# A four-layer graph network: four PSUM banks for the first layer's pair products, and a row of shifts added by VectorE instead of TensorE

## The edit

In `scatter_by_source` the pair product goes to bank 4 + n % 4 instead of 4 + n % 2, and waits for ScalarE's copy of the pair four before it instead of two. `node_product` loses its parameter `row` and the matmul of one partition that added it; in the last layer's two calls VectorE adds the row of shifts in the operation that copies the product from PSUM. In the second call it multiplied by a mask there; this now is a second operation on the sums, behind a semaphore.

```diff
@@ -512,13 +512,13 @@
     return nc.gpsimd.tensor_tensor(rows, group_of(sources[0], group), group_of(sources[1], group), ALU.add)
 
 
-def node_product(nc, m, sources, weight, put, row=None):
+def node_product(nc, m, sources, weight, put):
 
 
 
 
     with ExitStack() as ctx:
-        s = sems(nc, "brought", "turned", "columns", "product", "put")
+        s = sems(nc, "brought", "turned", "columns", "product", "put", "partial")
         block = ctx.enter_context(nc.Block())
 
         @block.gpsimd
@@ -554,10 +554,7 @@
                     pe.wait_ge(s["columns"], after(g, b + 1))
                     for q in range(lo, hi):
                         to = m.psum[4 + n * 2 + b][:, (q - lo) * P:(q - lo + 1) * P]
-                        last = nc.tensor.matmul(to, m.turned[n][:, q * P:(q + 1) * P], weight[:, :],
-                                                start=True, stop=row is None)
-                        if row is not None:
-                            last = nc.tensor.matmul(to, m.ones[0:1, :], row[0:1, :], start=False, stop=True)
+                        last = nc.tensor.matmul(to, m.turned[n][:, q * P:(q + 1) * P], weight[:, :], start=True, stop=True)
                     last.then_inc(s["product"], 1)
 
             pe.sem_inc(s["columns"], 4)
@@ -584,7 +581,7 @@
                 g = 2 * i + n
                 for b, (lo, hi) in enumerate(BANKS):
                     dve.wait_ge(s["product"], after(g, b + 1))
-                    put(g, lo, hi, m.psum[4 + n * 2 + b][:, 0:(hi - lo) * P]
+                    put(dve, s["partial"], g, b, m.psum[4 + n * 2 + b][:, 0:(hi - lo) * P]
                         .rearrange("p (b f) -> p b f", f=D)).then_inc(s["put"], 1)
 
             in_pairs(dve, GROUPS, body)
@@ -592,7 +589,31 @@
 
 def put_rows(nc, to):
 
-    return lambda g, lo, hi, rows: nc.vector.tensor_copy(group_of(to, g, lo, hi), rows)
+    return lambda dve, partial, g, b, rows: nc.vector.tensor_copy(group_of(to, g, *BANKS[b]), rows)
+
+
+def row_over(m, b):
+
+    lo, hi = BANKS[b]
+    return m.shift_row[:, 0:D].unsqueeze(1).to_broadcast([P, 2 * (hi - lo), D])
+
+
+def put_shifted_rows(nc, m, to):
+
+    return lambda dve, partial, g, b, rows: nc.vector.tensor_tensor(group_of(to, g, *BANKS[b]), rows, row_over(m, b), ALU.add)
+
+
+def put_shifted_rows_with_edges(nc, m, to):
+
+    def put(dve, partial, g, b, rows):
+        lo, hi = BANKS[b]
+        has_edge = m.din[:, bass.ds(g * (2 * GP) + 2 * lo, 2 * (hi - lo))].unsqueeze(2).to_broadcast([P, 2 * (hi - lo), D])
+        part = group_of(to, g, lo, hi)
+        nc.vector.tensor_tensor(part, rows, row_over(m, b), ALU.add).then_inc(partial, 1)
+        dve.wait_ge(partial, g * 2 + b + 1)
+        return nc.vector.tensor_tensor(part, part, has_edge, ALU.mult)
+
+    return put
 
 
 def settle(engine):
@@ -782,8 +803,8 @@
                         if j % CH == 0:
                             pe.wait_ge(attr_in[c % 2], i * (8 * CHUNKS) + c // 2 * 16 + 16)
 
-                        pe.wait_ge(s["row"], q - 1 + PAIRS_EARLY)
-                        nc.tensor.matmul(m.psum[4 + n % 2][:, 0:P], m.pair_ring[c % 2][:, n % 8 * P:(n % 8 + 1) * P],
+                        pe.wait_ge(s["row"], q - 3 + PAIRS_EARLY)
+                        nc.tensor.matmul(m.psum[4 + n % 4][:, 0:P], m.pair_ring[c % 2][:, n % 8 * P:(n % 8 + 1) * P],
                                          m.w_pair[:, :], start=True, stop=True).then_inc(s["hid"], 1)
                     pe.wait_ge(s["onehot"], ahead(k, EARLY))
 
@@ -819,7 +840,7 @@
                     a_.activation(out_i[:, slot:slot + 2, REC_SRC:REC], m.pack[:, bass.ds(t, 2), :], ACT.Copy)
                     act.wait_ge(s["hid"], q + 1)
                     a_.activation(out[:, slot:slot + 2, REC_HID:REC_HID + D],
-                                  m.psum[4 + n % 2][:, 0:P].rearrange("p (s f) -> p s f", f=D), ACT.Copy).then_inc(s["row"], 1)
+                                  m.psum[4 + n % 4][:, 0:P].rearrange("p (s f) -> p s f", f=D), ACT.Copy).then_inc(s["row"], 1)
 
                     act.wait_ge(s["scaled"], q + 1)
                     a_.activation(z, m.zero[:, :], ACT.Copy).then_inc(s["cleared"], 1)
@@ -1788,15 +1809,11 @@
 
             layer_norm(nc, m)
             norm_of_edge_input(nc, m)
-            node_product(nc, m, [m.h], m.w["l3_h"], put_rows(nc, work.rearrange("p (b f) -> p b f", f=D)), row=m.shift_row)
+            node_product(nc, m, [m.h], m.w["l3_h"], put_shifted_rows(nc, m, work.rearrange("p (b f) -> p b f", f=D)))
             keep_table(nc, m, work.rearrange("p (b f) -> p b f", f=D))
             gather_by_tile(nc, m, a, 3)
             norm_of_edge_output(nc, m)
-            has_edge = lambda g, lo, hi: m.din[:, bass.ds(g * (2 * GP) + 2 * lo, 2 * (hi - lo))].unsqueeze(2)\
-                .to_broadcast([P, 2 * (hi - lo), D])
-            node_product(nc, m, [first], m.w["l3_b"],
-                         lambda g, lo, hi, rows: nc.vector.tensor_tensor(group_of(second, g, lo, hi), rows, has_edge(g, lo, hi),
-                                                                         ALU.mult), row=m.shift_row)
+            node_product(nc, m, [first], m.w["l3_b"], put_shifted_rows_with_edges(nc, m, second))
             columns_of(nc, m, [([m.h], m.w["l3_x"]), ([second], m.w["l3_agg"])], work, ACT.Identity, m.col["l3_u"])
             batch_norm(nc, m, work, m.col["g2a"], m.col["b2a"], ACT.Relu)
             product_of_columns(nc, m, work, m.w["l3_out"], columns_in_h)
```

## What the kernel has to compute

```python
h = relu(layernorm(x));  x = x + L0(h, src, dst, edge_weight)
h = relu(layernorm(x));  x = x + L1(h, src, dst)
h = relu(layernorm(x));  x = x + L2(h, src, dst, edge_attr)
h = relu(layernorm(x));  x = x + L3(h, src, dst, edge_attr, u)

# L0
out = segment_sum(edge_val[:, None] * (x @ hamilton)[dst], src)
y = tanh(batch_norm(out, gamma, beta))

# L3 (_bn: batch norm over all edges or all nodes)
h = concatenate([x[dst], edge_attr], axis=1)
h = relu(_bn(h @ W1a, g1a, b1a))
h = _bn(h @ W1b, g1b, b1b)
agg = segment_sum(h, src) / maximum(count, 1)[:, None]
h2 = concatenate([x, agg, u[batch]], axis=1)
h2 = relu(_bn(h2 @ W2a, g2a, b2a))
return _bn(h2 @ W2b, g2b, b2b)
```

## The kernel as it stood

| | |
|---|---|
| time, median of 3 runs | 11086.27 us (11083.29 to 11087.76) |
| the profiled execution: its time, its span | 11082.46 us, 11080.8 us |
| granted TensorE clock, mean | 0.521 of full speed |
| busy: PE | 7337.7 us (66%) |
| busy: PEld | 5787.7 us (52%) |
| busy: DVE | 6041.2 us (55%) |
| busy: ACT | 2007.6 us (18%) |
| busy: POOL | 6494.8 us (59%) |
| first to last pair product (L786) | 370.9 to 2897.2 us |
| first to last row product (L560) | 8589.9 to 10961.6 us |

### Its profile

The page is one execution under the profiler, slowest core; times in us unless marked ns, Lnnn a source line. Parts: engine busy times, 40 slices in busy tenths (PEclk is TensorE's granted clock), DMA queues, the critical chain, the costliest instruction groups (busy, mean ns, idle before and its releaser), DMA issues. The chain is left out here.

```text
span 11080.8 us, 191807 instructions
## 1 busy us (share of the span) xinstructions
PE 7337.7 (66%) x27426; PEld 5787.7 (52%) x27427; DVE 6041.2 (55%) x25199; ACT 2007.6 (18%) x7994; POOL 6494.8 (59%) x6969
## 2 busy tenths in 40 slices
PE   0655555554577758888888556555656788888886
PEld 0544444444577756666666334333434566666665
DVE  7666666666555554444444555555555355555553
ACT  3233333333100010000000022222221122122221
POOL 0466666666300027777777377777773577777770
PEclk9555555555555555555555555555556555555556
DMA  2222222232233312222222122222220222222220
GB/s 41 74 90 87 86 90 88 86 91 86 91 117 117 117 40 54 54 54 54 54 52 54 36 54 54 54 54 52 54 54 14 64 81 81 79 80 81 79 75 12
DMA packets 398422, 757.34 MB, mean 68 GB/s; under 512 B 205481, under 2 KB 208585, under 8 KB 370508
## 3 DMA queue, kind: packets, MB, share of 16 engines
q1 hardware_dynamic: 183966, 470.72, 14.0%
q0 software_dynamic: 212992, 275.61, 10.6%
q10 hardware_dynamic: 432, 2.16, 0.0%
HBM read 620.49 MB, written 127.51 MB: 68 GB/s over the span
## 5 line engine op out<-in xcount | busy, mean ns | idle before, releaser
L1190 POOL DMA_INDIRECT arena<-node_table,idx x4992 | 4758.8, 953 | 1762.5 <-issue 1103.0
L1121 PE MATMUL banks<-arena,onehot 128*128 x10560 | 3689.4, 463 | 1293.2 <-ACT arena L1175 545.0
L1121 PEld LDWEIGHTS banks<-arena,onehot 128*128 128x128 f32 x10560 | 2637.6, 311 | 2163.2 <-issue 1816.5
L841 POOL DMA_INDIRECT sorted_edges<-arena,idx x1664 | 1610.9, 968 | 1017.3 <-issue 625.5
L1067 DVE TENSOR_SCALAR onehot<-iota_row,block_base,edge_tables 128x128 f32<-128x128 f32 x5280 | 1887.3, 359 | 394.4 <-PE banks L1121 296.5
L1076 DVE TENSOR_TENSOR arena<-arena,banks 128x65 f32 (+2 forms) x5280 | 1288.2, 244 | 1370.1 <-PE banks L1121 1340.7
L1175 ACT ACTIVATE arena<-arena 128x64 f32<-128x64 f32 x3328 | 854.2, 257 | 3367.5 <-DVE arena L1063 3366.1
L786 PE MATMUL banks<-w_pair,arena 128*128 128x128 f32 x1664 | 661.8, 501 | 1182.3 <-ACT arena L821 1181.9
L1063 DVE TENSOR_TENSOR arena<-arena 128x64 f32<-128x64 f32 x3328 | 762.3, 229 | 1116.1 <-DMA arena<-node_table,idx 1025.8
L786 PEld LDWEIGHTS banks<-w_pair,arena 128*128 128x128 f32 x1664 | 416.7, 311 | 1338.5 <-ACT arena L821 1337.9
L1144 PE MATMUL banks<-arena 128*64 128x65 f32 x3322 | 795.4, 343 | 393.5 <-ACT arena L1175 393.5
(11 more groups left out here) (263 smaller groups left out, 3523.9 us busy)
## 6 DMA issues: line engine op xcount, KB each, us to landing
arena<-sorted_edges SPq DMA_DIRECT2D x208, 1048.0 KB, 4.8
arena<-in_attr_t SPq DMA_DIRECT2D x208, 512.0 KB, 3.6
arena<-node_table,idx POOLq DMA_INDIRECT x4992, 2.4
arena<-row_keys SPq DMA_DIRECT2D x110, 512.0 KB, 4.9
arena<-in_attr_pairs SPq DMA_DIRECT2D x104, 512.0 KB, 5.7
sorted_edges<-arena,idx POOLq DMA_INDIRECT x1664, 2.3
node_table<-arena SPq DMA_DIRECT2D x3, 3136.0 KB, 12.6
idx<-src_index SPq DMA_DIRECT2D x208, 8.0 KB, 1.7
```

The costliest lines, as they stand in the source:

```text
L841: nc.gpsimd.indirect_dma_start(m.sorted, bass.IndirectOffsetOnAxis(ap=m.idx[:, j % (4 * CH):j % (4 * CH) + 1], axis=0), m.out_ring[:, slot ...
L1121: nc.tensor.matmul(to, m.onehot[:, j % 4, :], rows, start=True, stop=True).then_inc(s["summed"], 1)
L1190: nc.gpsimd.indirect_dma_start(slot(j), None, m.table, bass.IndirectOffsetOnAxis(ap=m.idx[:, j:j + 1], axis=0)).then_inc(gathered[j % 32], 16)
```

## Measured

Run time went down by 4.7%.

The kernel after the change takes 10564.65 us (median of 8 runs, 10560.84 to 10569.38), the kernel before 11084.88 us beside it (8 runs, 11082.95 to 11087.76): 520 us less, a ratio of 0.953 with a 95% interval of 0.952 to 0.9541. The forecast was 10,640 us with a range of 10,570 to 10,770.

The account below looks back on a forecast made before the run. The prediction took a waiting loop to pace the scatter by source, then GpSimd, and TensorE to pace the last layer's two products: 11,086 - 375 - 71 = 10,640 us, range 10,570 to 10,770.

Parts of the forecast that it names:

- a loop of 2.69 us for two tiles: Scatter by source: pair product, ScalarE's copy, VectorE's addition and TensorE's tile products wait in a circle, 2.69 us per two tiles.
- GpSimd's scatters as the bound: Scatter by source: with the copy four pairs back, GpSimd sets the pace at 1.284 us a tile.
- The floor: Scatter by source: 1664 tiles at GpSimd's 1.284 us each, 2,137 us.
- the deduction from it: Scatter by source: up to 404 us go from about 2,540 us; 375 counted, as round ends and index steps stay partly exposed.
- its estimate of 0.92 us a tile and 0.2 us for loads and indices: Scatter by source: VectorE's own rate once the loop opens, plus register loads and index step.
- the price of the row product: Last layer's two products: 98 row products at 0.72 us from start to start, 71 us leave.
- VectorE would hide its new work: Last layer's two products: VectorE has idle time for the addition and second operation; under 1 us is exposed.
- both terms: 375 us less in the scatter by source and 71 us less in the last layer's two products.
- the fast end of the range: Whole kernel: the lower limit of the predicted time, 10,570 us.
- The strongest way to slower: Scatter by source: busier VectorE hinders GpSimd's descriptor work, a tile takes 10% longer, 11,269 us; slower given 0.02.

## Looking back

### Why the prediction was partly wrong

The main cause of the measured 520 us is the wait of the first layer's pair product. The forecast said that this product waits for ScalarE's copy of the pair two before, that the copy stands behind VectorE's addition and that behind TensorE's own tile products, in a loop of 2.69 us for two tiles in which no engine is full. It said that a wait four pairs back opens the loop and leaves GpSimd's scatters as the bound. All of that was shown. With this part alone the kernel took 10693.6 us instead of 11092.48 us, 399 us less. With four banks but the old wait it took 11094.04 us, no less than before; so the banks are worth nothing by themselves: they are what makes the longer wait allowed. (No run took the longer wait on two banks, where a product would overwrite one that is not copied yet.) With the wait three pairs back it took 10676.82 us instead of 11083.45 us, already the full gain, because the bound has then moved.

The floor was nearly right and the deduction from it was not. GpSimd's rate before, busy time and issue together, was 1.284 us a tile, 2,137 us for 1664 tiles. The forecast set this against 2,541 us, the pace of the stage's middle taken for all tiles, and so had 404 us to win; in the trace before, first and last scatter lie 2523.0 us apart. After the change they lie 2123.1 us apart, 1.277 us a tile, 14 us under the floor. The forecast took only 375 of its 404 us, on the ground that round ends and index steps would not all be hidden. But the issue time in the 1.284 us already held whatever GpSimd itself spends at the round ends, that issue time fell over the stage from 625.5 to 577.2 us, and the waits for the indices fell from 386.0 us to 0.3 us. Mis-sized: 375 us, measured 399 us.

VectorE had enough room, as forecast, but less than its estimate of 0.92 us a tile and 0.2 us for loads and indices. From 1500 to 2500 us of the trace after it handled 763 tiles and waited 80 us for other engines, so up to 1.21 us a tile are its own, against GpSimd's 1.277. It is the next bound, and close.

The step that failed is the price of the row product. The forecast took the matmul of one partition that added the row of shifts in the last layer at the 0.72 us between its start and the next, 98 times, 71 us. This treats the instructions beside it as they were. With this part alone the kernel took 10977.31 us instead of 11092.48 us, 115 us less. The missing 44 us are the products and transposes that stayed: 7 products and their transposes took 11.5 us a group with the row products, 5.1 us of it the row products themselves, and 2.3 us without. That they should still take 6.4 us was the hidden assumption.

The trace before already held the right price. Two earlier calls of the same function have no row of shifts, and 49 products, as many as in the later calls, took 15.1 and 14.7 us from first to last weight load, against 74.1 us in each of the two calls with it:

```profile
L557 PEld LDWEIGHTS banks<-w_hamilton,arena x98: 190/192/337, 281.0 to 296.1; 128*128 128x128 f32 x98
L557 PEld LDWEIGHTS banks<-w_l,arena x98: 190/192/287, 4036.3 to 4051.0; 128*128 128x128 f32 x98
...
L557 PEld LDWEIGHTS banks<-w_l_h,arena x98: 186/332/337, 8589.2 to 8663.3; 128*128 128x128 f32 x98
L557 PEld LDWEIGHTS banks<-w_l_b,arena x98: 186/333/337, 10886.6 to 10960.7; 128*128 128x128 f32 x98
```

The difference over two calls, some 118 us, is within 4 us of what was measured. It needs no price for any single instruction.

That the one-partition form is to blame, and not the number of matmuls, was shown by giving the same row product 128 partitions, as a product with the identity: 10991.68 us instead of 11092.48 us, 101 of the 115 us with every matmul still in place. With ones in place of the identity it was 102 us. Two things lie in it, and the timelines tell them apart, while no run changed one without the other. First, TensorE's granted clock: in the first call of the kernel before it rose to the full level (1.00, 2.4 GHz) right behind the first transposes, which took the 3.2 us from 8586.4 us, was 1.00 from 8590 to 8593 us while products and row products alternated, and from 8594 us on was at the half level (0.50, 1.2 GHz), though TensorE's records cover 71.63 of the 73 us behind 8593. With the scatter's part alone it did not rise in that call at all. Without the row product, or with it on all partitions, it rose and stayed at 1.00. Second, the start to start at the full level: 0.41 us when weights on one and on 128 partitions alternate, 0.22 us when all are on 128. The Trainium skill, in "TensorE: Matmul & The Clock Gate", section "Part 1: The HAM clock gate", has a busy array at 2.4 GHz and an idle one at 1.2 GHz. No pause stands before the fall in this trace: the records cover each microsecond from 8590 to 8595. Whether the array itself counts as busy there, no run here shows.

So the reason for the fall stays open between two: the few partitions as such, or the slower succession that comes with them. The ends of the records are modelled, and with one and 128 partitions in turn the starts lay 0.41 us apart where the same work on 128 partitions starts every 0.22 us, so the array may have stood still in between. No run kept all products on 128 partitions and spaced them that far, or the reverse. Another stage of the kernel before, from 4560 to 4620 us, has no one-partition product and runs at 0.50 with TensorE's records covering 53.93 of 60 us; it shows only that few partitions are not needed for half the clock.

The forecast that VectorE would hide its new work holds for the first call. In the second one, where it does two operations instead of one for each bank, it is busy for 15.66 of the 19 us behind the first product, and TensorE waited for it 3 times, 2.6 us in all. The two calls took the same time before, 80.2 and 80.6 us as a whole; after, they take 20.9 and 25.1 us. So the second operation costs some 4 us, where the forecast had under 1 us; this is already in the 115 us.

With both terms as measured, 11,085 - 399 - 115 = 10,571 us, which is within 6 us of the result. The two terms were too low by 24 and 44 us, 68 of the 75 us between forecast and result, and the fast end of the range left 70 us for both. Either miss alone would have stayed inside it. That the result lies 5 us outside and not just inside is chance; that both terms were too low, and the product's by more than half of its size, is not. The strongest way to slower, a busier VectorE that hinders GpSimd, did not show: one scatter took 968 ns before and 973 ns after.

### What to carry to other kernels

When engines wait for one another in a circle and none is full, the depth in pairs or buffers at which the circle closes is the thing to change. Check that the wait moves with the buffers, since more banks behind the old wait gave nothing, and price the gain by the next engine's rate with its issue time in it. When an instruction leaves a dense stream on TensorE, look at the granted clock and at the shape of that instruction before taking its own time as its price, and compare the stream with one elsewhere in the kernel that lacks it: here a row added by a matmul on one partition cost 115 us, and about 14 us of that would have been left on 128 partitions.

### What the runs showed of the hardware

TensorE's granted clock fell from 1.00 to 0.50 in a stream in which every second product used one partition and in which its records cover every microsecond, and stayed at 1.00 in the same stream with 128 partitions, with the identity as with ones. And at a granted clock of 1.00 two float32 products of 128 columns start 0.41 us apart where weights on one partition and on 128 alternate, 0.22 us apart where all are on 128. The Trainium skill, in "TensorE: Matmul & The Clock Gate", section "Part 3: Packing small matmuls — row/col tiling", says that a weight load overlaps with running matmuls only when the row groups differ. The measurement here is otherwise: with the same 128 rows throughout, weight loads were busy for 23.15 and matmuls for 23.34 of 25 us, so most of each load lay beside a matmul. Where 1 and 128 rows alternated, the two were busy for 51.48 and 71.63 of 73 us, which overlap as well, but at the half level 0.22 to 0.23 us of idle time stood before each weight load of such a pair.
